# First layer's self attention: the maximum on VectorE, the exponential on ScalarE from the score banks, and the top-16 mask by comparison

### What does this kernel compute?

```python
# layer 0, self attention (WIN = L = 128, one window)
scores = jnp.einsum('bnqhd,bnkhd->bnhqk', q, k) / jnp.sqrt(jnp.float32(D)).astype(h.dtype)
attn = jax.nn.softmax(scores, axis=-1)
o = jnp.einsum('bnhqk,bnkhd->bnqhd', attn, v).reshape(B, L, C)
# layer 0, cross attention
scores = jnp.einsum('bqhd,bkhd->bhqk', q, k) / jnp.sqrt(jnp.float32(D)).astype(h.dtype)
top_s, top_i = jax.lax.top_k(scores, TOPK)          # TOPK = 16
attn = jax.nn.softmax(top_s, axis=-1)
vg = jnp.take_along_axis(v_bh[:, :, None, :, :], top_i[..., None], axis=3)
o = jnp.einsum('bhqk,bhqkd->bqhd', attn, vg).reshape(B, L, C)
# layer 0, feed-forward
u = h @ w_m1 + b_m1
a, b = (u[..., :HID], u[..., HID:])
return jax.nn.silu(a) * b @ w_m2 + b_m2
```

### What does the change do?

In layer 0's self attention alone, DVE's step c only takes the maxima, negated. The scale is now put into the queries (and their bias) when they are copied to SBUF. A new ACT step, xs, takes the exponential straight from the score bank, one activation per head with the head's negated maximum as bias, and writes `prob`; PE turns that, and e is a plain copy. The four score banks are now read by ACT as well as by DVE before the next unit may write them, and DVE may overwrite a maximum only when the earlier xs has read it. In layer 0's cross attention the step le is gone: POOL compares the rest with the value that DVE put over the 16 largest, which gives 1 for them and 0 elsewhere, and multiplies the exponentials by it. The order texts of all engines are new ones, for layer 0, layers 1 and 2, and layer 3; one is shown in part.

```diff
 ORDER = { "act": (
-        """km.X0+0 e.X7-1 o.X1-1 e.S0+1 h.X0+0 ot.X1-1 ke.X0+0 qe.X0+0 e.S1+1 e.S2+1 e.S3+1 xe.X0+0 le.X0+0
-        o.S0+1 xe.X1+0 h.M0-1 le.X1+0 e.X0+0 xe.X2+0 ua.M0-1 ot.S0+1 e.X1+0 ua.M1-1 le.X2+0 xe.X3+0 le.X3+0
...
+        """ot.X1-1 xs.S2+1 ke.X0+0 xs.S3+1 qe.X0+0 e.S0+1 e.S1+1 e.S2+1 h.M0-1 e.S3+1 xe.X0+0 o.S0+1 xe.X1+0
+        ua.M0-1 e.X0+0 ua.M1-1 ua.M2-1 xe.X2+0 e.X1+0 xe.X3+0 ua.M3-1 ua.M4-1 xs.S4+1 ot.S0+1 xs.S5+1
...
+def actsub(l, a):
+    return l == 0 and a == S
...
                 elif kind == "mask":
-                    wait(pool, "le", g, a, i)
+                    wait(pool, "rest", g, a, i)
                     wait(pool, "xe", g, a, i)
                     r = i % R
                     p = prob[:, r, :, :].rearrange("p h t -> p (h t)")
                     rest = left[:, r % 2, :, :].rearrange("p h t -> p (h t)")
-                    nc.gpsimd.tensor_tensor(p, p, rest, ALU.subtract).then_inc(s["mask"], 1)
+                    nc.gpsimd.tensor_scalar(rest, rest, NEG, None, ALU.is_le).then_inc(s_taken, 1)
+                    pool.wait_ge(s_taken, NTH["mask", g, a, i])
+                    nc.gpsimd.tensor_tensor(p, p, rest, ALU.mult).then_inc(s["mask"], 1)
...
# ACT, step qe
-                    col = b0 + (B_Q if a == S else B_XQ)
+                    bias, col = (qbias, 0) if actsub(l, a) else (biasT, b0 + (B_Q if a == S else B_XQ))
                     for c in range(KC):
                         ins = nc.scalar.activation(
                             qT[:, a, c, :, :].rearrange("p s t -> p (s t)"), src[:, c * 2 * T:(c + 1) * 2 * T],
-                            ACT.Identity, bias=biasT[:, col + c:col + c + 1])
+                            ACT.Identity, bias=bias[:, col + c:col + c + 1], scale=SCALE if actsub(l, a) else 1.0)
...
-                elif kind == "le":
+                elif kind == "xs":
                     r = i % R
-                    wait(act, "rest", g, a, i)
+                    wait(act, "c", g, a, i)
+                    u = UNIT_BEFORE.get((g, a, i // R))
+                    if u is not None:
+                        wait(act, "t", u[0], u[1], R * u[2] + r)
                     for h in range(HG):
-                        ins = nc.scalar.activation(left[:, r % 2, h, :], left[:, r % 2, h, :], ACT.Exp,
-                                                   bias=negm[:, r, h:h + 1], scale=SCALE)
-                    ins.then_inc(s["le"], 1)
+                        ins = nc.scalar.activation(prob[:, r, h, :], bank[r][:, h * T:(h + 1) * T],
+                                                   ACT.Exp, bias=mx[:, r, h:h + 1])
+                    ins.then_inc(s["xs"], 1)
...
# ACT, step e
-                    if cfg["topk"] and a == X:
+                    if (cfg["topk"] and a == X) or actsub(l, a):
                         nc.scalar.activation(p, src[:, :], ACT.Copy).then_inc(s["e"], 1)
...
# DVE, residual
+                    if res_read[q]:
+                        wait(dve, *res_read[q])
+                    res_read[q] = (bank_kind, g, a, q)
                     link(nc.vector.tensor_tensor(res[:, q, :], src, gate[:, a, g % 2, q, :], ALU.mult))
...
# DVE, step c
+                    if actsub(l, a):
+                        u = UNIT_BEFORE.get((g, a, i // R))
+                        if u is not None and actsub(u[0] // PAIRS, u[1]):
+                            wait(dve, "xs", u[0], u[1], R * u[2] + r)
+                        elif g > 0:
+                            wait(dve, "xs", g - 1, a, R + r) if i // R == 0 else wait(dve, "xs", g, a, r)
+                        elif i // R == 1:
+                            wait(dve, "xs", g, a, r)
+                        nc.vector.tensor_reduce(mx[:, r, :], sc, AX.X, ALU.max, negate=True).then_inc(s["c"], 1)
+                        return
                     link(nc.vector.tensor_reduce(mx[:, r, :], sc, AX.X, ALU.max))
...
# PE, step S: the banks' readers
+                        if actsub(u[0] // PAIRS, u[1]):
+                            wait(pe, "xs", u[0], u[1], R * u[2] + R - 1)
...
# PE, step t
+                    elif actsub(l, a):
+                        wait(pe, "xs", g, a, i)
                     else:
                         wait(pe, "c", g, a, i)
```

More of the change, by code:

```diff
@@ L57 @@
     "pe": (
[L58 to L68, removed]
@@ L69 @@
-        down.M0-1 out_proj.S1+1""",
-        None,
[L71 to L75, removed]
@@ L76 @@
-        up.M2-1 V.X0+0 up.M3-1""",
+        """x_turn.X0+0 out_back.X1-1 k.X0+0 out_proj.X1-1 q.X0+0 v.X0+0 t.S0+1 S.X0+0 t.S1+1 x_turn.M0-1 t.S2+1
+        t.S3+1 down.M1-2 V.S0+1 up.M0-1 up.M1-1 t.X0+0 up.M2-1 t.X1+0 up.M3-1 up.M4-1 S.S1+1 out_turn.S0+1
+        out_back.S0+1 t.X2+0 out_proj.S0+1 t.X3+0 up.M5-1 S.X1+0 V.X0+0 x_turn.S0+2 up.M6-1 t.S4+1 t.S5+1
+        t.S6+1 q.S0+2 t.S7+1 out_turn.X0+0 up.M7-1 k.S0+2 V.S1+1 v.S0+2 out_turn.S1+1 out_back.X0+0
+        down.M0-1 t.X4+0 out_back.S1+1 out_proj.X0+0 S.S0+2 out_proj.S1+1 t.X5+0 t.X6+0 t.X7+0 V.X1+0
@@ new lines @@
+        ctx_turn.X0+1 out_turn.X1+0""",
+        """t.X6-1 out_proj.S1+0 t.X7-1 ctx_turn.X0+0 S.S0+1 V.X1-1 v.S0+1 t.S0+1 out_turn.X1-1 x_turn.X0+0
+        k.X0+0 out_back.X1-1 q.X0+0 t.S2+1 t.S1+1 out_proj.X1-1 S.X0+0 t.S3+1 down.M1-2 x_turn.S0+2
+        x_turn.M0-1 v.X0+0 V.S0+1 t.X0+0 t.X1+0 up.M0-1 out_turn.S0+1 t.X2+0 t.X3+0 S.S1+1 up.M1-1 up.M2-1
+        out_back.S0+1 up.M3-1 up.M4-1 t.S4+1 V.X0+0 S.X1+0 t.S5+1 out_proj.S0+1 up.M5-1 t.S7+1 out_turn.X0+0
+        t.S6+1 q.S0+2 V.S1+1 out_back.X0+0 t.X4+0 up.M6-1 up.M7-1 t.X5+0 out_turn.S1+1 k.S0+2 out_proj.X0+0
@@ new lines @@
+        out_back.S1+1 down.M0-1""",
+        None,
+        """down.M1-3 x_turn.M0-2 t.X0-1 x_turn.S0+1 t.X1-1 out_turn.S0+0 up.M0-2 t.X2-1 t.X3-1 q.S0+1 S.S1+0
+        up.M1-2 out_back.S0+0 up.M2-2 k.S0+1 up.M4-2 up.M3-2 t.S4+0 V.X0-1 S.X1-1 t.S5+0 t.S6+0 t.S7+0
+        out_turn.X0-1 ctx_turn.X0+0 out_proj.S0+0 out_back.X0-1 V.S1+0 k.X0+0 out_turn.S1+0 t.X4-1
+        out_proj.X0-1 out_back.S1+0 t.X5-1 t.X6-1 up.M5-2 out_proj.S1+0 t.X7-1 up.M7+1 S.S0+1 V.X1-1 v.S0+1
+        out_turn.X1-1 x_turn.X0+0 down.M0-2 q.X0+0 t.S0+1 v.X0+0 t.S1+1 out_back.X1-1 t.S2+1 t.S3+1
@@ L77 @@
+        out_proj.X1-1 V.S0+1 up.M6+0 S.X0+0""",
     ),
     "act": (
-        """km.X0+0 e.X7-1 o.X1-1 e.S0+1 h.X0+0 ot.X1-1 ke.X0+0 qe.X0+0 e.S1+1 e.S2+1 e.S3+1 xe.X0+0 le.X0+0
-        o.S0+1 xe.X1+0 h.M0-1 le.X1+0 e.X0+0 xe.X2+0 ua.M0-1 ot.S0+1 e.X1+0 ua.M1-1 le.X2+0 xe.X3+0 le.X3+0
-        ua.M2-1 ua.M3-1 e.X2+0 ua.M4-1 e.X3+0 ua.M5-1 o.X0+0 h.S0+2 ua.M6-1 e.S4+1 e.S5+1 ch.X0+1 e.S6+1
-        e.S7+1 ot.X0+0 xe.X4+0 km.S0+3 o.S1+1 le.X4+0 xe.X5+0 ua.M7-1 le.X5+0 ke.S0+2 xe.X6+0 le.X6+0
-        ot.S1+1 qe.S0+2 xe.X7+0 le.X7+0 e.X4+0 e.X5+0 e.X6+0""",
@@ new lines @@
+        ua.M0-1 e.X0+0 ua.M1-1 ua.M2-1 xe.X2+0 e.X1+0 xe.X3+0 ua.M3-1 ua.M4-1 xs.S4+1 ot.S0+1 xs.S5+1
+        xs.S6+1 xs.S7+1 e.X2+0 e.X3+0 ua.M5-1 km.S0+2 o.X0+0 h.S0+2 ua.M6-1 km.X0-2 xe.X4+0 e.S4+1 e.S5+1
+        e.S6+1 qe.S0+2 e.S7+1 xe.X5+0 ua.M7-1 ke.S0+2 o.S1+1 xe.X6+0 xe.X7+0 ot.X0+0 e.X4+0 ot.S1+1 e.X5+0
+        e.X6+0 e.X7+0 xs.S0+2 o.X1+0 xs.S1+2 ch.X0+1 h.X0+1""",
+        """km.S0+1 e.X6-1 e.X7-1 ch.X0+0 o.X1-1 e.S0+1 h.X0+0 ke.X0+0 ot.X1-1 xs.S0+3 qe.X0+0 e.S1+1 e.S2+1
+        xe.X5-1 xe.X0-4 xs.S3+2 km.X0-2 e.S3+1 h.S0+2 xe.X3-4 xs.S7+4 h.M0-1 xe.X1+2 e.X0+0 o.S0+1 xs.S2+2
@@ new lines @@
+        e.X1+0 ua.M0-1 e.X2+0 xs.S4+4 e.X3+0 ua.M1-1 ua.M2-1 xs.S5+3 xs.S1-1 ot.S0+1 ua.M3-1 ua.M4-1 e.S4+1
+        o.X0+0 xe.X6+0 e.S5+1 ua.M5-1 e.S6+1 e.S7+1 qe.S0+2 o.S1+1 xe.X7+4 ot.X0+0 xs.S6+0 e.X4+0 ua.M6-1
+        xe.X4-1 ua.M7-1 e.X5+0 xe.X2-4 ke.S0+2 ot.S1+1""",
+        None,
+        """ot.S0+0 xs.S1+0 ua.M6-1 xe.X2+3 ua.M3-2 e.S4+0 xs.S5-4 xs.S3+4 o.X0-1 e.S5+0 e.S6+0 xe.X1+2 e.S7+0
+        ua.M7+0 ch.X0+0 ot.X0-1 o.S1+0 km.S0+1 ke.X0+0 e.X4-1 xe.X5-1 xe.X3+1 ot.S1+0 e.X5-1 e.X6-1 e.X7-1
@@ L95 @@
+        o.X1-1 ua.M4-2 xs.S6+1 h.X0+0 km.X0+0 qe.X0+0 xs.S0-1 e.S0+1 xe.X4-1 e.S1+1 xe.X0-1 ot.X1-1 e.S2+1
+        e.S3+1 o.S0+1 h.M0-1 e.X0+0 xs.S7+4 h.S0+2 e.X1+0 xs.S4+0 ua.M0-1 xs.S2+1 e.X2+0 qe.S0+2 xe.X7-1
+        ua.M5+2 e.X3+0 xe.X6-1 ua.M1-1 ua.M2-1 ke.S0+2""",
     ),
     "dve": (
-        """res.X1-1 stat.M0-1 c.X0+0 norm.M0-1 rest.X0+0 c.X1+0 mres.M1-2 rest.X1+0 c.X2+0 on.S0+1 ve.X0+0
-        rest.X2+0 um.M0-1 c.X3+0 rest.X3+0 norm.C0+1 um.M1-1 res.S0+1 c.S4+1 um.M2-1 rot.S0-4 um.M3-1 c.S5+1
@@ L99 @@
[L99 to L103, removed]
@@ L104 @@
-        um.M3-1 c.S6+1 c.S7+1 um.M4-1 rest.X4-3 rest.X6-3 rest.X2-1 res.S0+1 on.X0+0 um.M5-1 c.X4+0 c.X5+0
-        norm.S0+3 c.X6+0 rot.X0+0 rest.X7+0 um.M6-1 rest.X0+0 um.M7-1 res.X0+0 norm.C0+1 rot.S0+2 on.S1+1
-        c.X7+0 stat.C0+2 rot.S1+2 mres.M0-1 rest.X3+0 res.S1+1 stat.X0+1 c.S0+2 norm.X0+1""",
-        None,
-        """res.S1+0 c.S1+1 stat.X0+0 c.S2+1 stat.C0+0 rest.X1+2 um.M3-2 norm.X0+0 mres.M0-2 ve.S0+1 rest.X2+1
```

(33 more changed lines are left out.)

16 lines of the change are left out of this document (11 added, 5 removed).

### What did one profiled run look like?

The page is one execution under the profiler, slowest core; times in us unless marked ns, Lnnn a source line. Parts: engine busy times, 40 slices in busy tenths (PEclk is TensorE's granted clock), DMA queues, the critical chain, the costliest instruction groups (busy, mean ns, idle before and its releaser), DMA issues.

```text
span 1864.2 us, 39543 instructions
## 1 busy us (share of the span) xinstructions
PE 1712.9 (92%) x14027; PEld 1398.5 (75%) x14027; DVE 1405.2 (75%) x4050; ACT 1100.2 (59%) x2465; POOL 388.6 (21%) x450
## 2 busy tenths in 40 slices
...
DMA packets 53464, 65.54 MB, mean 35 GB/s; under 512 B 3324, under 2 KB 49384, under 8 KB 52744
## 3 DMA queue, kind: packets, MB, share of 16 engines
...
## 4 chain that ended last, share of the span: by engine, by line
PE 78%; DVE 8%; issue 5%; ACT 4%; SPq 2%; POOL 2%; DMA 1%; ACTq 0%; DVEq 0%; POOLq 0%
PE bank L1163 14%; PE bank L1123 11%; PE bank L1174 10%; PE bank L1092 10%; PE bank L1112 7%; PE bank L1133 7%; PE bank L1089 5%; PE bank L1153 5%; PE bank L1140 3%; PE bank L1064 2%; POOL arena L609 1%; PE bank L1145 1%; DVE arena L861 1%; DVE arena L848 1%; DVE mx L928 1%
## 5 line engine op out<-in xcount | busy, mean ns | idle before, releaser
L928 DVE TENSOR_REDUCE mx<-bank 128x4 f32<-128x512 f32 x448 | 305.3, 682 | 78.2 <-PE bank L1112 76.4
L736 ACT ACTIVATE arena<-bank 128x512 f32<-128x512 f32 x448 | 249.7, 599 | 179.3 <-PE bank L1123 176.8
L932 DVE TENSOR_TENSOR arena<-bank,mx 128x512 f32<-128x512 f32 x448 | 309.8, 691 | 15.5
L1123 PE MATMUL bank<-const,arena 128*128 128x128 f32 x2048 | 286.3, 279 | 30.2 <-POOL arena L609 12.1
L1163 PE MATMUL bank<-arena,wm 128*128 128x256 f32 x1280 | 304.1, 382 | 1.7 <-ACT arena L665 1.7
L1123 PEld LDWEIGHTS bank<-const,arena 128*128 128x128 f32 x2048 | 234.6, 142 | 77.6 <-issue 42.1
L1163 PEld LDWEIGHTS bank<-arena,wm 128*128 128x128 f32 x1280 | 233.7, 190 | 36.5 <-issue 8.1
L1092 PE MATMUL bank<-arena,wa 128*128 128x256 f32 x1024 | 246.6, 385 | 1.8 <-ACT arena L665 1.8
L1174 PE MATMUL bank<-wm,arena 128*128 128x256 f32 x1024 | 234.4, 382 | 2.2 <-DVE arena L966 1.1
L1174 PEld LDWEIGHTS bank<-wm,arena 128*128 128x128 f32 x1024 | 190.1, 190 | 36.5 <-issue 7.6
L1092 PEld LDWEIGHTS bank<-arena,wa 128*128 128x128 f32 x1024 | 188.8, 193 | 27.9 <-issue 4.6
...
## 6 DMA issues: line engine op xcount, KB each, us to landing
...
```

The source lines that it names most:

```text
L736: nc.scalar.activation(p, src[:, :], ACT.Exp, scale=SCALE).then_inc(s["e"], 1)
L928: link(nc.vector.tensor_reduce(mx[:, r, :], sc, AX.X, ALU.max))
L932: nc.vector.tensor_tensor(prob[:, r, :, :], sc, mx[:, r, :].unsqueeze(2).to_broadcast([P, HG, T]), ALU.subtract).then_inc(s["c"], 1)
L1123: ins = turn(dst[:, h * T:(h + 1) * T], prob[:, r, h, :], ident)
```

### What were the times without the change?

| | |
|---|---|
| median of 3 runs | 1867.78 us (1864.97 to 1869.17) |
| profiled execution | 1865.95 us, its span 1864.2 us |
| PE busy | 1712.9 us, 92% |
| DVE busy | 1405.2 us, 75% |
| ACT busy | 1100.2 us, 59% |
| POOL busy | 388.6 us, 21% |

### What was predicted before the run?

DVE was taken to bound layer 0, then PE: 427 + 26 us idle = 453 of 480 us, 27 less, plus a microsecond or so at layer 0's ends; 1868 - 28 = 1840 us, range 1820 to 1864 us.

### Faster or slower?

About level: a run takes 0.45% more time than it did.

The changed kernel takes 1875.31 us (median of 5, 1870.18 to 1877.68) against 1864.97 us for the kernel before (median of 5, 1863.52 to 1869.17): ratio 1.0045, 95% interval 1.0031 to 1.0059. It is slower by some 8 us by the ratio, 10 us by the two medians, where 28 us less were forecast. The profiled execution took 1870.18 us, the fastest of the five, so its trace shows less of the loss than the medians do.

What follows compares the result with a forecast made beforehand.

Steps and rivals of the forecast that it cites:

- DVE bounded layer 0: Layer 0's steady part: DVE, busy 454.1 of 480 us, is the bound, with PE close behind at 426.9 us.
- 62 subtractions: Layer 0's steady part: DVE loses 62 instructions of 691 ns, 42.9 us, and falls to about 411 us, below PE.
- 26 us of idle beside the busiest engine stay 26: Layer 0's steady part: 26 us idle beside DVE stay as allowance over PE's 427 us, giving 453, 27 us less.
- The other layers' new orders are worth nothing, since PE was full there: Layers 1 and 2: PE is busy in all 600 of 600 us, so new orders change nothing either way.
- POOL's second pass: Layer 0's masks: at most 1.3 us each, 77 us in all; POOL goes to about 230 of 480 us, far from full.
- ACT: the sum: Layer 0: ACT loses 75.7 us of exponentials, gains 71 us for 62 self attention steps, and stays at about 378 us.
- the handover through ACT: Layer 0's score banks: 64 steps each 0.5 us longer add 32 us less DVE's few, about 1885 us; slower 0.10.

### Why was the prediction wrong?

**DVE bounded layer 0: true as a share, wrong as a price.** DVE was busy for 454 of 480 us, and the forecast read from it that DVE time is layer time. The runs price it by place. In the changed kernel with the later layers' orders as before (1869.4 us), putting as much DVE work back into the self attention (43 us in all) cost 8 to 12 us; taking 42 us from the top-16 search of the cross attention won 17 us (1852.2 us). And the kernel before, with its full DVE, won 9.5 us when only ACT was relieved of its table loads (relu for silu in layer 0). The Trainium skill, Perfetto Trace Analysis, section on identifying the most-contended engine, says to take the engine with the highest occupancy and to optimise it first; here 44 us less of subtractions on that engine, within this change, gave nothing, and the measurement decides. Its next section, on the optimisation strategy, says to find the gaps on the engine chosen and what blocks it there. This case's gaps opened with the change: between 225 and 677 us DVE's work fell by 34.5 us (428.4 to 393.9), the layer did not get shorter, and DVE's waits for PE grew from 12.0 to 45.3 us. A smaller slip of the forecast: of the 62 subtractions that it took from DVE in 480 us, 14 belong to layer 1 and stayed, so DVE fell to 415 us and not 411.

**"26 us of idle beside the busiest engine stay 26": this is the step that failed.** The forecast added the idle time that DVE had (26 of 480 us) to PE's busy time, as if PE would become the new bound, and got 27 us from it. PE's own idle time between 225 and 677 us was 46 us before and still 41 us after, and more than half of it after, 26 us, is waits for DVE, in turn with DVE's for PE: PE waits for DVE's normalised output (15.5 us), then DVE waits for PE's next scores (20.6 us, none before) and projection (13.4 us, 2.7 before). Neither engine is full, and the subtraction was taken out of just that stretch. The main cause of the missing gain in layer 0 is this: most of the freed time lay where DVE then stands still for PE, so that layer 0, with the later orders as before, ends at 711.0 us where it ended at 710.2. This is measured with the changed orders: with the work put back the loss was 8 to 12 us and not 43. The little that PE's waits shrank did not shorten the layer either: PE's busy time between 225 and 677 us rose by 5.7 us. A part of that is matmul records that the trace before lacks (3142 against 3176); another is the clock: 112 matmuls of the output projection took 34.9 us instead of 30.4, four of them 2.05 us at a granted clock of 0.50, after PE had stood still for 1.69 and 0.43 us, where they take 1.03 us elsewhere. The Trainium skill, TensorE: Matmul & The Clock Gate, section on HAM oscillation, describes PE falling back to the slow clock in a wait, in its example for a DMA, and starting its next work cold. The trace agrees as far as the slow start behind waits goes, here short ones for DVE and ACT; the granted clock of layer 0's steady part fell from 0.98 to 0.97.

**"The other layers' new orders are worth nothing, since PE was full there": wrong, and the largest measured part of the slowdown.** With these orders put back and layer 0 as changed, the kernel took 1869.4 us instead of 1875.3; by the ratios 0.34% or 6 of the 8 us. A full engine leaves nothing to win, but it can be made to wait: under the new orders PE waits once in each pair of layers 1 and 2 for DVE, 6.1 us in 600. By the rows it waits because DVE's own instructions got longer: beside a POOL product DVE's residual addition took 1.29 us instead of 0.43, and DVE was busy for 449.8 of these 600 us where it was busy for 427.4 with the same operations. With the old orders both numbers are back (600.0 us of PE, 427.4 of DVE).

**POOL's second pass: the price nearly right, the conclusion not.** It was bounded by 1.3 us and takes 1.49. POOL stayed far from full, 242 of 480 us. Yet the mask half alone, on the kernel before, cost 5.6 us (1870.3 against 1864.7) while it took 65 us of work off ACT in 452: the mask is a link between the search and the turn of a tile, where its length counts, not POOL's share. PE's wait for it grew from 6.8 to 10.6 us. In a kernel whose orders turn the tile sooner, and the self attention's output later, it reached 23.9 us; that kernel took 1892 us.

**ACT: the sum right, by luck.** The new exponentials cost 1.15 us a step, and ACT's load in 480 us of layer 0 fell by 4 us as summed. But two errors cancel in it: 48 such steps fall into that time, not 62 (55.3 us instead of 71), and ACT's table loads rose from 42 to 54 (15.4 us more). The slower way that the prediction named, the handover through ACT, is not what happened as far as ACT's load goes: the changed kernel without layer 0's table loads took 1876.4 us, no less. That the score banks are held longer for ACT is not ruled out: in the stretch shown the next scores start 0.4 us after ACT's last exponentials end. Across all layers ACT gained 65 us, with 157 table loads instead of 97, and that was not foreseen.

What stays open: the shorter self attention is worth 8 to 12 us by the work put back, and layer 0 still ends where it did. The mask eats 5.6 us of that by its own run, made in the old orders; the rest may be the longer hold of the score banks or the new orders. The self attention half was not run by itself, so this is not shown. No single wait was found that holds a pair of layer 0 at 65 us: writing the cross attention's scores earlier halved DVE's wait for them and raised others. Whether other orders would bring the gain was not tried beyond that one and the changed operations in the old orders with their exponentials placed by hand, at 2003.6 us.
